# One wait fewer at the scans of two recurrences, and no filler matmuls in the first span

## What was changed

The wait for `g_kept` (VectorE's own product that stands beside the tanh in the scan's input), and in the leaky recurrence the one for `l_leaked`, move from between the transpose and the scan to ahead of the transpose, behind its wait for the matmuls. So does the wait of a half's first step for the ring that GpSimd fills. In front of the scan only the wait for the tanh or the sigmoid is left. The three bf16 matmuls of a step in the leaky span alone are taken out, but for the steps that already had other work in their place; the eight that open each span stay.

```diff
                         if n == 2 * KC - 1:
                             last.then_inc(early_ps, 1)
-                    elif not (with_l and with_g):
-
-                        for _ in range(3):
-                            pe.matmul(k.banks[2][0:B, :], warm[:, 0:B], warm[:, :], start=True, stop=True)
...
                         dve.wait_ge(h_ps, st + 1)
-                        dve.transpose(th[:], bank[H][p][:, 0:P]).then_inc(pre_h, 1)
+                        dve.wait_ge(g_kept, st + 1)
                         if s == 0:
                             dve.wait_ge(g_added, i * 2 + p + 1)
-                        dve.wait_ge(g_kept, st + 1)
+                        dve.transpose(th[:], bank[H][p][:, 0:P]).then_inc(pre_h, 1)
                         dve.wait_ge(cand, st + 1)
                         dve.tensor_tensor_scan(pairs_at(k.h_gru, u + 1), times_g[:], add_g[:], 0.0, ALU.mult, ALU.add).then_inc(g_h, 1)
                     if with_l:
                         dve.wait_ge(l_ps, st + 1)
-                        dve.transpose(tl[:], bank[L][p][:, 0:P]).then_inc(l_pre, 1)
+                        dve.wait_ge(l_leaked, st + 1)
                         if s == 0:
                             dve.wait_ge(x_ring_in, i * 2 + p + 2)
-                        dve.wait_ge(l_leaked, st + 1)
+                        dve.transpose(tl[:], bank[L][p][:, 0:P]).then_inc(l_pre, 1)
                         dve.wait_ge(l_gate, st + 1)
                         dve.tensor_tensor_scan(up[:], x_ring[:, p, 2 * S * s:2 * S * s + 2 * S], add_l[:], 0.0, ALU.mult, ALU.add).then_inc(l_summed, 1)
```

## The computation

```python
# layer 0, leaky recurrence
gate = sigmoid(h @ Wh.T + z_t @ Wz.T + b)
h_new = tanh(h * (1 - alpha) + gate * z_t)
# layer 1: mixture of 16 experts, tokens routed by a hash, two matmuls each
# layer 2, GRU
z = sigmoid(xzt + h @ U_z + vz)
r = sigmoid(xrt + h @ U_r + vr)
hh = tanh(xht + r * h @ U + vh)
h_new = (1.0 - z) * h + z * hh
# layer 3: a low-rank adapted matmul of every step
```

## The kernel as it stood

| what | before |
|---|---|
| median of 3 runs (lowest to highest) | 11134.19 us (11132.61 to 11135.84) |
| profiled execution: its own time, its span | 11139.48 us, 11137.6 us |
| TensorE matmul busy | 10292.5 us (92%) |
| VectorE busy | 4723.7 us (42%) |
| ScalarE busy | 2403.8 us (22%) |
| granted TensorE clock, whole span | 0.986 |
| granted clock, 300 to 1200 us (leaky span alone) | 1.00, TensorE busy 77% |
| granted clock, 50 to 70 us (before the first step) | 0.50 |
| step of the leaky span alone | about 2.3 us |
| step of the shared spans, and of the last | about 4.0 us each |

### Profiler output for the unedited kernel

One profiled execution on the slowest core, in us unless ns is written; L12 is line 12 of the kernel. 1 busy time (PEld: TensorE's weight loads), 2 busy tenths in 40 slices (PEclk: granted clock), 3 DMA queues, 4 the chain that ended last, 5 costly groups with the idle time before them and its releaser, 6 DMA issues. The chain is left out here.

```text
span 11137.6 us, 611378 instructions
## 1 busy us (share of the span) xinstructions
PE 10292.5 (92%) x285193; PEld 8186.0 (73%) x285199; DVE 4723.7 (42%) x19229; ACT 2403.8 (22%) x10971; POOL 312.1 (3%) x739
## 2 busy tenths in 40 slices
PE   6777789999999889999999889999999889999999
PEld 4444448888888558888888468888888457777776
DVE  3333225555555335555555235555555233333333
ACT  1111102222222112222222112222222011111111
POOL 0000000000000000000000000000000000000000
PEclk9999999999999999999999999999999999999999
DMA  2000350000000440000000520000000610000000
GB/s 86 32 25 32 120 210 5 5 5 5 5 5 5 163 160 5 5 5 5 5 5 5 213 110 5 5 5 5 5 5 29 239 64 6 6 6 8 6 6 13
DMA packets 67492, 453.32 MB, mean 41 GB/s; under 512 B 8834, under 2 KB 8834, under 8 KB 39779
## 3 DMA queue, kind: packets, MB, share of 16 engines
q1 hardware_dynamic: 50658, 381.17, 8.7%
q10 hardware_dynamic: 9216, 16.78, 0.4%
q0 software_dynamic: 5120, 16.78, 0.4%
HBM read 364.30 MB, written 50.40 MB: 37 GB/s over the span
## 5 line engine op out<-in xcount | busy, mean ns | idle before, releaser
L119 PE MATMUL bank<-weights,h_gru 128*2 128x128 f32 x131072 | 4025.2, 274 | 154.2 <-DVE h_gru L725 153.5
L119 PEld LDWEIGHTS bank<-weights,h_gru 128*2 128x2 f32 x131072 | 3458.2, 111 | 567.4 <-DVE h_gru L725 543.4
L119 PE MATMUL bank<-weights,h_leaky 128*2 128x128 f32 (+1 forms) x65536 | 2175.1, 273 | 267.7 <-ACT h_leaky L611 267.6
L119 PE MATMUL bank<-weights,rh_run 128*2 128x128 f32 (+1 forms) x65536 | 2192.1, 274 | 31.1 <-DVE rh_run L708 11.1
L119 PEld LDWEIGHTS bank<-weights,h_leaky 128*2 128x2 f32 (+1 forms) x65536 | 1755.8, 97 | 561.3 <-ACT h_leaky L611 554.1
L119 PEld LDWEIGHTS bank<-weights,rh_run 128*2 128x2 f32 (+1 forms) x65536 | 1611.0, 97 | 576.7 <-DVE rh_run L708 568.5
L706 DVE STREAM_TRANSPOSE r_t_run<-bank 128x128 f32<-128x128 f32 x2048 | 648.4, 317 | 1163.7 <-PE bank L119 1162.6
L720 DVE STREAM_TRANSPOSE h_t_run<-bank 128x128 f32<-128x128 f32 x2048 | 648.3, 317 | 624.9 <-PE bank L119 622.1
L728 DVE STREAM_TRANSPOSE l_t_run<-bank 128x128 f32<-128x128 f32 x2048 | 648.0, 316 | 529.2 <-PE bank L119 508.2
L606 ACT ACTIVATE l_gate_and_h_run<-l_t_run 128x8 f32<-128x8 f32 x2048 | 443.9, 217 | 1798.4 <-DVE l_t_run L728 1798.4
L603 ACT ACTIVATE cand_and_keep_run<-h_t_run 128x8 f32<-128x8 f32 x2048 | 443.4, 216 | 1685.6 <-DVE h_t_run L720 1685.6
(11 more groups left out here) (159 smaller groups left out, 4127.2 us busy)
## 6 DMA issues: line engine op xcount, KB each, us to landing
weights<-in_w_key SPq DMA_DIRECT2D x64, 2048.0 KB, 8.5
weights<-in_w_value SPq DMA_DIRECT2D x64, 2048.0 KB, 13.2
ada_w_run<-in_w SPq DMA_DIRECT2D x16, 1024.0 KB
xin_run<-expert_in SPq DMA_DIRECT2D x64, 256.0 KB, 13.2
expert_out<-yo_run ACTq DMA_DIRECT2D x64, 256.0 KB, 10.4
weights<-in_wg SPq DMA_DIRECT2D x12, 1024.0 KB, 14.7
weights<-in_ug SPq DMA_DIRECT2D x12, 1024.0 KB, 22.0
acts<-in_x SPq DMA_DIRECT2D x8, 1024.0 KB, 20.0
```

The lines of the kernel that those rows point to most:

```text
L119: last = pe.matmul(bank[32 * j:32 * j + m, 0:P], states[:, q, :], w[:, q, j * P:(j + 1) * P], start=False, stop=(q == KC - 1), tile_positi ...
```

## Forecast, written ahead of the run

The recurrences' chain (matvec, transpose, sigmoid or tanh, scan) over 2,560 steps was taken to bound the time. 11134 us less 0.05 x 2,560 = 128 us gave 11006, stated as 11005 us, between 10940 and 11200.

## On the chip

Change in run time: +0.85%.

| | before | after |
|---|---|---|
| median of 6 runs each | 11132.83 us | 11229.2 us (11204.82 to 11244.07) |
| ratio, 95% interval | | 1.0085 (1.0072 to 1.0098) |
| profiled execution: its span | 11137.6 us | 11221.8 us |
| granted TensorE clock, whole span | 0.986 | 0.945 |

The account below looks back on a forecast made before the run.

Parts of the forecast that it names:

- That the clock would stay at 2.4 GHz: Leaky span without fillers: 1.08 us of matvec per 2.3 us step was expected to keep TensorE at 2.4 GHz.
- The fillers run in idle time and delay nothing: Leaky span: fillers sit in TensorE's idle time, so taking them away removes nothing from the chain.
- The price of a low clock: First span, rival: clock at 1.2 GHz, 0.41 x 512 = 210 us more, about 11216 us; slower had 0.24.
- That a scan starts later for a wait written ahead of the late one: VectorE's scans: each such wait costs 0.03 to 0.07 us; 0.05 taken, 128 us less over 2,560 steps.
- That the wait is free behind the transposes' own: VectorE's transposes: a second wait written behind the late one costs nothing, so no cost was taken there.
- That TensorE could take up the gain in the shared steps: GRU steps, shared ones included: TensorE's weight loads idle 0.265 us each for the scan, so TensorE can start earlier.

## Looking back

### Why the prediction was wrong

The main cause of the measured outcome: without its filler matmuls (the three bf16 matmuls on zeros in each step of the leaky recurrence alone) TensorE ran that span at a granted clock of 0.63 to 0.73 instead of 1.00. With the waits changed and the fillers kept the kernel took 10980.1 us, 160 us less than the kernel before beside it; with both changed, 11229.2 us, 96 us more. So about 256 us were lost with the fillers, against about 160 us won by the waits.

- **That the clock would stay at 2.4 GHz: this step failed.** It was argued from the 1.08 us of matmuls in every step of 2.3 us. The step of the changed kernel has them too and TensorE then stands idle for 1.2 us; windows of 300 us show 0.63, 0.70 and 0.73, with whole steps at 1.2 GHz and others at 2.4. The Trainium skill, TensorE: Matmul & The Clock Gate, Part 1, says that "the default state is throttled, and activity releases the throttle"; the runs agree: granted clock 1.00 with three fillers a step, 0.91 to 0.95 with one, and 0.60 to 0.73 with none. Nothing in the trace of before showed a recurrence without work in its gaps, so a clock of 1.00 there was no evidence that the recurrence could hold it by itself; it was evidence only of what it held with the fillers.
- **"The fillers run in idle time and delay nothing": right, and misleading.** With the fillers kept and the waits moved, steps of 2.23 us follow each other (matmuls at 704.55, 706.78 and 709.02 us), and in the changed kernel a step at full clock takes 2.23 us too, from 899.31 to 901.54 us. Their removal freed nothing in the chain and took the clock away from it.
- **The price of a low clock: the total came out near by luck, as errors of opposite sign met.** For the case that the clock fell to 1.2 GHz, 0.41 us a step over all 512 steps were said, 210 us, and a total of 11216 us with 128 us gained by the waits. The 0.41 rests on 32 matmuls that took 1.49 us just after the start; there the granted clock was 0.50 only until 70.1 us and 1.00 from 70.6 us on, so it rose within them. Wholly at 1.2 GHz a step's 32 matmuls took 1.90 us against 1.08, and the step 3.06 us against 2.23, so 0.83 us. But not all steps were slow. The first GRU scan came 222.5 us later than before, and 38.0 us earlier with the waits moved alone: 260.5 us, 0.51 us a step on average, what 314 of 512 steps at the low clock would cost. That the clock might fall was seen, and given a chance of 0.24; the forecast was built on the other case.
- **That a scan starts later for a wait written ahead of the late one: right, and the size was 0.07 us, not 0.05.** VectorE's idle before the GRU's scans fell from 726.0 to 577.5 us, 0.073 us each, and the four GRU spans became 0.072 us a step shorter. With the waits alone the kernel gained 160 us, where 128 had been said.
- **That the wait is free behind the transposes' own: right, and the order is why.** With both waits left at the scans, the one for the sigmoid or tanh written first, the kernel took 10975.0 us; with them moved to the transposes but written ahead of the wait for the matmuls, 11147.4 us beside 11139.7 us of the kernel before. The traces show the mechanism. The wait written first is carried by the scan or transpose itself, and each later one stands in an instruction of its own ahead of it, an EVENT_SEMAPHORE of 0.021 us (0.05 us where it carries two waits). In the kernel before, that instruction held the late wait in all 2,048 steps: the sigmoid ended at 914.37 us, it ran at 914.405, the scan started at 914.47, 0.10 us after the sigmoid's end. With the late wait written first the instruction holds the early wait, runs long before, and the scan starts 0.03 us after the sigmoid's end. The Trainium skill, Perfetto Trace Analysis, section Identifying Dependency Chains, says that an instruction waiting on several engines may have EventSemaphore instructions with the additional waits put ahead of it; the traces agree.
- **That TensorE could take up the gain in the shared steps: right.** Its weight loads waited for the GRU's scan for 543.4 us before, in 2,004 steps, and for 270.2 us after, in 523. The three shared spans became 38.6, 36.0 and 38.4 us shorter, the span of the GRU alone 34.8 us.

Two things stay open. The fillers' removal cost 297 us with the waits as before and about 256 us with them moved; the clock was lower in the former (0.60 to 0.64 against 0.63 to 0.73), with 327 slow steps in the first span against 277, and why was not isolated. And the shared spans were 7 to 10 us longer in the kernel with the fillers than in the one without them, at a granted clock of 1.00 in both, although no filler runs there.

### What to carry to other kernels

Work on zeros in an engine's idle time isn't free to take out: ask what clock the engine would be granted without it, and take a granted clock of 1.00 only as that of the kernel with all its work. Where an instruction in a chain has several waits, write the one that comes last in time first, and the others behind it: here that alone, on VectorE and with nothing moved, was worth 1.5%. A stage that ran at two clocks is priced by steps at either clock and by the share of each, not by one row near a transition.

### What the runs showed that was not expected

- One wait written ahead of the late one cost 0.07 us at a VectorE instruction, at scans (0.35 against 0.28 us of idle) and at the GRU's transposes (0.077 us) alike, although it had been met long before; two such waits cost 0.10 us at a scan (0.38 us of idle).
- The clock did not settle at one of its levels. In the changed kernel windows of 300 us of the same repeating steps averaged 0.63, 0.70 and 0.73, and its six runs spread over 39 us (11204.8 to 11244.1), while four runs with the fillers kept and the waits moved spread over 5.5 us.
- A step's 32 matmuls with four column tiles took 1.90 us at 1.2 GHz and about 1.07 us at 2.4 GHz, 1.8 times as long and not twice.
